# Side work moved to POOL, the last products in halves and a new hand-written order, in a four-layer cross-attention kernel on eight cores

## The chip, the cores and the metric

The kernel runs on all eight NeuronCores of one Trainium2 chip, in two dies of four cores. The batch of 16 is split, two elements to a core, and the cores never talk to each other. The metric is the device time in microseconds of the slowest core. TensorE multiplies matrices into PSUM, VectorE (DVE in the rows), ScalarE (ACT) and GpSimd (POOL) do the elementwise work, SyncE (SP) issues nearly all of the DMAs.

## The reference, cut to what matters

Each batch element has 128 rows `x` of 256 channels and a context of the same shape. Four layers follow one another, the output of one being the input of the next.

```python
# L0: grouped attention, 32 query heads on 8 key heads of 8 channels
q, k, v = x @ Wq + bq, ctx @ Wk + bk, ctx @ Wv + bv
x = layernorm(softmax(q k^T / sqrt(8) + mask) v @ Wo + bo + x) * gamma + beta
# L1: 16 heads along the channels, 256 keys; mean and spread of the values
mean, ex2 = softmax(masked(q k^T)) @ (v, v * v)
std = sqrt(relu(ex2 - mean * mean))
x = (masked_instance_norm(x, mask) * std + mean) * mask
# L2: 16 heads of 16 channels on the normalised context
a = layernorm(ctx) * ln_gamma + ln_beta
x = x + tanh(gate) * (softmax(masked(x Wq^T (a Wk^T)^T / 4)) (a Wv^T)) Wo^T
# L3: token shift, five mixes, a recurrence over the 128 rows, then a channel mix
xn = layernorm(x) * ln1_w + ln1_b;   sx = shifted(xn) - xn
x5 = xn + sx * (maa_stack + tanh((xn + sx * maa_x) @ maa_w1) @ maa_w2)   # k, w, v, r, g
s_t = k_t v_t + w_t s_(t-1);   out_t = r_t (u k_t v_t + s_(t-1))         # 32 heads, 8 x 8 states
x = x + groupnorm(out) * silu(g) @ Wo^T
xn = layernorm(x) * ln2_w + ln2_b;   sx = shifted(xn) - xn
x = x + sigmoid((xn + sx * fmr) Wr^T) * (relu((xn + sx * fmk) Wk^T) ** 2 @ Wv^T)
```

## The kernel before, in words

A core's two batch elements are called lane 0 and lane 1. Each lane owns four of the eight PSUM banks, `bank(0)` to `bank(3)`, and its own SBUF tiles. The weights stay in SBUF. There is no loop over tiles: one lane is one long straight list of steps on each of TensorE, ScalarE, VectorE and POOL, written as a Python generator `sequence(c)` that gives way after every step. What interleaves the two lanes is a string for each engine in `ORDER` (line 63): `0` takes the next step of lane 0, `1` that of lane 1, and `w` on TensorE puts in a filler, one bf16 product of ones into a PSUM area that is free at that point (`keep_warm`, line 838). Engines work through their lists in order, so a step that waits for a semaphore holds up every later step of both lanes on that engine.

The stages of a lane, with the lines that the text speaks of:

- **First attention.** Query and key projections are split into fp16 parts, turned and put side by side. Scores are formed twice, once to read the row maxima off PSUM (`max0` on TensorE, four reductions on VectorE, L1235) and once with the maxima subtracted, for the exponentials (ScalarE, L927). The mask is copied into the PSUM bank before a product is added to it; ScalarE does most of these copies (L849), VectorE some (L1275).
- **The context norm.** VectorE forms its statistics (L1201), POOL the reciprocal root by a power (L1115), VectorE the normalised context `CH` (L1251). TensorE turns it at `cx_t`.
- **Key masks.** VectorE makes the mask columns `KM`, `MK` and copies them into the padded columns of the keys of the second and third attention, `KN1`, `KN2` (L1258 to L1264).
- **Second attention.** Eight max reductions (L1321), 16 exponentials (L979). Beside it the instance norm: the masked input `XM1` (VectorE, L1316), its two sums (ScalarE, L971 and L973), the scalars (POOL, L1124 to L1134), the norm (POOL, L1138 and L1140).
- **Third attention.** Two reductions (L1370), four exponentials (L1009), the product norm (L1382, L1383), the output projection and the residual (L1389).
- **Recurrence layer.** Statistics, root (POOL L1115), normalised rows `XH3` (L1396). They are turned, scaled into `XNT`, and subtracted from themselves shifted by one (L1407). Column 0 of `XNT` is the previous row, copied from `SMALL` (L1400). Then the mix (L1419), five mix products (L729, multiplied out on VectorE at L1426; POOL adds, L1151), projections (L356), and four times a pair of states: TensorE spreads the values (L758), VectorE multiplies (L1444) and scans (L1448), POOL multiplies by the receptance (L1156), TensorE sums (L789). The initial state goes into column 0 of `A3` (L1433). `A3` reuses the memory of the third attention's probabilities.
- **Tail.** Group norm, output product in two parts, of `GB` (L805) and of `YT` (L819), residual `X4` (L1483) and its statistics, root, transposes, shift, the key mix on VectorE (L1489) and the receptance mix on POOL (L1164 to L1166), key, receptance and value products (all L356), and the output (L1498, L1499).

The order of a step inside its lane is the order of the code; the order between the lanes is the string alone. The semaphores of each lane and engine group count in the order of `SIGNALS`.

## Time and profile before

| what | value |
|---|---|
| median of 3 runs | 164.8 us (164.6 to 165.32) |
| the profiled execution, its own time | 164.76 us |
| its span, slowest core | 163.0 us (the cores: 162.4 to 163.0) |
| granted TensorE clock, all cores | 1.000 |
| TensorE busy | 146.1 us, 90%, of it 107 fillers |
| VectorE busy | 116.6 us, 72% |
| ScalarE busy | 87.9 us, 54% |
| POOL busy | 38.3 us, 24% |

A row of a timeline gives the start, the occupied time, the engine, the line, the operation, output and input tiles, shapes and a count of merged instructions; in brackets stands how long the engine had been idle before it and what released it. Occupied times of neighbours overlap, since instructions are pipelined: the next start tells the spacing. An fp32 product shows as two records. Names are shortened to their letters, so `XM` is `XM1`, `PROB` also `A3` and the mixes, `KT` also `XKR`. A granted clock of 1.00 is 2.4 GHz.

### The profile page before, as it was taken

The page shows a single profiled execution, that of the slowest core. Times are in us where ns is not written, and L with a number is a line of the kernel's source. Part 1 is how long each engine was busy: PE and PEld are TensorE (multiplying, and loading weights), DVE is VectorE, ACT ScalarE, POOL GpSimd, SP SyncE. Part 2 cuts the span into 40 slices and gives each one's busy share as a digit, 9 for nine tenths or more (in the row PEclk, how much of TensorE's full clock was granted, in tenths as well). Part 3 has the DMA queues.
Part 4 walks back from the last instruction along what each step waited for, and adds up shares of the span by engine and source line. Part 5 has one row for each costly group of instructions (what it writes and reads, how often), then busy time and mean ns, then how long its engine had stood idle before and what let it go on. Part 6 is the DMA issues. An engine that isn't in the chain of part 4 may idle for free.

```text
span 163.0 us, 3187 instructions; the slowest of 8 cores (162.4 to 163.0 us)
## 1 busy us (share of the span) xinstructions
PE 146.1 (90%) x1263; PEld 94.5 (58%) x1263; DVE 116.6 (72%) x247; ACT 87.9 (54%) x187; POOL 38.3 (24%) x71
## 2 busy tenths in 40 slices
PE   6779888989999989899987969979999999988882
PEld 2456635646644454343534645548898889865571
DVE  5158999764799799950046987376769799987762
ACT  2429799986862356779995625622421705405220
POOL 8501010001000136710000000003444926302550
PEclk9999999999999999999999999999999999999999
DMA  4889999810000000000000000000000000000000
GB/s 151 163 246 239 127 271 296 263 75 2 4 0 0 0 4 0 2 4 0 0 4 0 0 4 0 0 4 4 0 0 0 4 0 0 0 0 4 0 32 32
DMA packets 3749, 7.89 MB, mean 48 GB/s; under 512 B 1075, under 2 KB 2323, under 8 KB 3350
## 3 DMA queue, kind: packets, MB, share of 16 engines
q1 hardware_dynamic: 3444, 7.64, 18.0%
q8 instruction: 10, 0.16, 0.4%
q10 hardware_dynamic: 290, 0.04, 0.1%
q14 instruction: 5, 0.04, 0.1%
HBM read 7.42 MB, written 0.26 MB: 47 GB/s over the span
## 4 chain that ended last, share of the span: by engine, by line
PE 44%; DVE 19%; issue 15%; ACT 11%; DMA 4%; POOL 4%; POOLq 1%; ACTq 0%; DVEq 0%
PE PB L356 9%; PE PB L840 4%; DMA IDH<-in_ident_h 4%; PE PB L572 4%; PE PB L579 4%; DVE NM L1235 3%; PE PB L729 3%; PE PB L380 2%; PE PB L385 2%; ACT PROB L979 2%; PE PB L758 2%; DVE PROB L1444 2%; ACT PROB L927 2%; POOL KT L1164 2%; PE PB L470 1%
## 5 line engine op out<-in xcount | busy, mean ns | idle before, releaser
L840 PE MATMUL PB<-OPEN 128*128 128x512 bf16 (+1 forms) x107 | 28.5, 354 | 1.4 <-DVE OPEN L1175 1.4
L1115 POOL TENSOR_TENSOR RSTD<-VE,NHALF 128x1 f32<-128x1 f32 x6 | 3.7, 609 | 77.0 <-DVE VE L1204 77.0
L979 ACT ACTIVATE PROB<-PB 128x512 f32<-128x512 f32 x32 | 17.2, 603 | 5.0 <-PE PB L572 4.9
L1321 DVE TENSOR_REDUCE NM<-PB 128x4 f32<-128x1024 f32 x16 | 18.6, 1218 | 0.0
L849 ACT ACTIVATE PB<-M 128x512 f32<-128x512 f32 (+1 forms) x18 | 14.0, 788 | 3.9 <-PE PB L392 2.8
L840 PEld LDWEIGHTS PB<-OPEN 128*128 128x128 bf16 x107 | 9.1, 101 | 9.9 <-issue 5.8
L849 ACT ACTIVATE OTT<-PB 128x512 f32<-128x512 f32 (+1 forms) x16 | 8.3, 517 | 8.7 <-PE PB L356 5.7
L356 PE MATMUL PB<-PROB,W 128*128 128x128 f32 (+2 forms) x88 | 12.1, 282 | 0.1
L380 PE MATMUL PB<-IDH,QN 128*128 128x128 f16 x96 | 7.1, 220 | 5.0 <-DVE QN L1210 2.5
L356 PEld LDWEIGHTS PB<-PROB,W 128*128 128x128 f32 (+2 forms) x88 | 10.4, 179 | 1.8 <-DVE PROB L1419 0.6
L1448 DVE TENSOR_TENSOR_SCAN PROB<-WS,PROB 128x512 f32<-128x512 f32 x8 | 10.5, 1308 | 0.3
L927 ACT ACTIVATE PROB<-PB 128x512 f32<-128x512 f32 x16 | 9.3, 598 | 2.0 <-PE PB L462 1.9
L1156 POOL TENSOR_TENSOR PROB<-PROB,OTT 128x512 f32<-128x512 f32 x6 | 8.8, 1480 | 6.6 <-DVE PROB L1448 6.6
L1235 DVE TENSOR_REDUCE NM<-PB 128x8 f32<-128x1024 f32 x8 | 9.5, 1218 | 0.2 <-PE PB L432 0.2
L380 PEld LDWEIGHTS PB<-IDH,QN 128*128 128x128 f16 x96 | 5.6, 98 | 6.9 <-DMA IDH<-in_ident_h 2.1
L572 PE MATMUL PB<-QT,KT 27*128 27x256 f16 x64 | 8.7, 273 | 0.7 <-ACT PROB L979 0.5
L579 PE MATMUL PB<-PROB,V 128*32 128x256 f32 x128 | 8.6, 385 | 0.5 <-ACT PROB L979 0.4
L1151 POOL TENSOR_TENSOR PROB<-PROB,XNT 128x256 f32<-128x256 f32 x8 | 6.8, 869 | 8.5 <-DVE PROB L1426 8.4
L856 ACT ACT_TABLE_LOAD x5 | 6.4, 1283 | 3.2 <-issue 3.1
L758 PE MATMUL PB<-OTT,SEL 128*128 128x256 f32 x32 | 7.9, 380 | 0.0
L789 PE MATMUL PB<-PROB,SEL 128*128 128x256 f32 x32 | 7.9, 379 | 0.0
L1343 DVE RECIPROCAL RS<-PB 128x32 f32<-128x32 f32 x2 | 0.7, 358 | 9.4 <-PE PB L385 9.4
(215 smaller groups left out, 306.3 us busy)
## 6 DMA issues: line engine op xcount, KB each, us to landing
W<-in_wall SPq DMA_DIRECT2D x1, 2272.0 KB
SEL<-in_sel SPq DMA_DIRECT2D x1, 1152.0 KB
W<-in_wall SPq DMA_DIRECT2D x1, 1024.0 KB, 12.7
XC<-in_xc_in SPq DMA_DIRECT2D x2, 256.0 KB, 8.0
FQ<-in_first_q SPq DMA_DIRECT2D x1, 384.0 KB, 4.0
FKV<-in_first_kv SPq DMA_DIRECT2D x1, 256.0 KB, 4.2
M<-in_masks SPq DMA_DIRECT2D x2, 128.0 KB, 6.2
CXT<-in_turned SPq DMA_DIRECT2D x1, 256.0 KB, 5.8
```

Source lines behind the costliest of these rows:

```text
L356: last = mm(dst, lhs[n], weights[n], start=(n == 0 and not biased), stop=(n == len(lhs) - 1 and bias is None))
L380: last = pe.transpose(dst[:, P * n:P * n + P], src[:, P * n:P * n + P], IDH[:, :])
L572: last = mm(bank(u % 2)[:, D * k:D * k + D], KT1[rows_, c, 4 * k + tt_, :], QT[rows_, c, tt_:8:4, :], start=True, stop=True)
L579: last = mm(PB[32 * jj:32 * jj + 32, 4 * c + 2 + tt_ // 2, D * (tt_ % 2):D * (tt_ % 2) + D], V1[:, c, H1 * half + 4 * tt_ + jj, :], PROB[: ...
L758: last = mm(bank(1 + i % 2)[:, D * d:D * d + D], SEL[:, 2 * i + d, :], KV3[c][:, 1, :], start=True, stop=True)
L840: mm(free, OPEN[:, 0:P], OPEN[:, 0:free.shape[-1]], start=True, stop=True)
L849: return act.activation(o, a, ACT.Copy, scale=scale)
L927: act.activation(PROB[:, c, u, :], bank(u % 2), ACT.Exp).then_inc(sem["exp_done0"], 1)
L979: act.activation(PROB[:, c, u % 8, :], bank(u % 2), ACT.Exp).then_inc(sem["exp_done1"], 1)
L1235: dve.tensor_reduce(NM[:, c, :].rearrange("p (k g) -> p g k", g=4)[:, g0:g0 + 2, 4 * half:4 * half + 4], pair(2 - 2 * (n % 2)).rearrange(" ...
L1321: dve.tensor_reduce(NM[:, c, 16 * a + 8 * p:16 * a + 8 * p + 8].rearrange("p (t u) -> p u t", u=4)[:, j0:j0 + 2, :], pair(2 * (n % 2)).rea ...
L1448: dve.tensor_tensor_scan(run, flat(WS[:, c]), run, 0.0, ALU.mult, ALU.add).then_inc(sem["sc3"], 1)
```

## The change

1. POOL takes over, for each lane, the mask columns, the context norm `CH`, the masked input `XM1`, the state column of `A3` and both column copies of `XNT`. New semaphores `mk_set`, `column_set` and `s0_set` tell VectorE.
2. For lane 1 alone the receptance mix goes from POOL to VectorE.
3. The last output product, the residual and its statistics, and the value product and final products are done in two halves of 128 columns. The second half goes to another bank, and the part of `GB` for it becomes a step of its own.
4. The four strings are new. TensorE has 82 fillers instead of 107.

```diff
@@ TensorE @@
-                    mm(bank(2)[:, 0:D], GB[c][:, P * n:P * n + P], wcol("o3", n), start=(n == 0), stop=False)
+                    mm(bank(2)[:, 0:P], GB[c][:, P * n:P * n + P], wcol("o3", n, 0, P), start=(n == 0), stop=False)
...
+                for n in range(NC):
+                    mm(bank(0)[:, 0:P], GB[c][:, P * n:P * n + P], wcol("o3", n, P, D), start=(n == 0), stop=False)
+                yield
                 pe.wait_ge(sem["y3"], at("y3", 1))
-                for n in range(NC):
-                    last = mm(bank(2)[:, 0:D], YT[c][:, n, :], wcol("o3", n), start=False, stop=(n == NC - 1))
-                last.then_inc(sem["y3_o"], 1)
-                yield bank(0)
+                for half, k in enumerate((2, 0)):
+                    for n in range(NC):
+                        last = mm(bank(k)[:, 0:P], YT[c][:, n, :], wcol("o3", n, P * half, P * half + P), start=False, stop=(n == NC - 1))
+                    last.then_inc(sem["y3_o"], 1)
+                yield bank(3)
...
-                pe.wait_ge(sem["xr3"], at("xr3", 1))
+                if c:
+                    pe.wait_ge(sem["xr3_last"], NC)
+                else:
+                    pe.wait_ge(sem["xr3"], at("xr3", 1))
...
-                to_tokens(bank(0)[:, 0:D], "fv3", KK[c]).then_inc(sem["ff2"], 1)
+                for half in range(2):
+                    project(bank(half)[:, 0:P], [KK[c][:, n, :] for n in range(NC)],
+                            [wcol("fv3", n, P * half, P * half + P) for n in range(NC)]).then_inc(sem["ff2"], 1)
@@ POOL @@
+                pool.wait_ge(km_in, 16)
+                pool.tensor_scalar(KM[:, c, :], KMR[:, c, :], 1.0, NEG, ALU.subtract, ALU.mult).then_inc(sem["pool"], 1)
+                pool.tensor_copy(MK[:, c, :], KMR[:, c, :]).then_inc(sem["mk_set"], 1)
...
                 rsqrt(RSTDC[:, c, :], VEC[:, c, :], "c_var", "c_rstd")
+                pool.wait_ge(sem["c_rstd"], at("c_rstd", 1))
+                pool.tensor_scalar(CH[:, c, :], XC[:, c, 1, :], MVC[:, c, 0:1], RSTDC[:, c, :], ALU.subtract, ALU.mult).then_inc(sem["c_hat"], 1)
...
+                pool.wait_ge(sem["x1"], at("x1", 1))
+                pool.wait_ge(sem["mxf"], at("mxf", 1))
+                tt(XM1[:, c, :], X1[:, c, :], MXF[:, c, :], ALU.mult).then_inc(sem["xm1"], 1)
...
+                pool.wait_ge(small_in, 16)
+                pool.tensor_copy(XNT[:, c, :, 0], lane_small(c, NC * S3 + NC, NC)).then_inc(sem["column_set"], 1)
...
+                pool.wait_ge(sem["pv_done2"], 4)
+                pool.tensor_copy(A3[c][:, :, :, 0], lane_small(c, 0, NC * S3).rearrange("p (n d) -> p d n", n=NC)).then_inc(sem["s0_set"], 1)
@@ VectorE (the removed instructions are those named above) @@
-                yield from norm3(X4[:, c, :], 2)
+                for half, k in enumerate((2, 0)):
+                    part = X4[:, c, P * half:P * half + P]
+                    dve.wait_ge(sem["y3_o"], at("y3_o", half + 1))
+                    tt(part, bank(k)[:, 0:P], X3[:, c, P * half:P * half + P], ALU.add).then_inc(sem["x4"], 1)
+                    dve.wait_ge(sem["x4"], at("x4", half + 1))
+                    last = dve.bn_stats(STH[:, c, half, :], part)
...
+                if c:
+                    for n in range(NC):
+                        stt(XKR[c][:, 1, n, :], SX[:, c, n, :], vec("fmr", n), XNT[:, c, n, 1:T + 1], ALU.mult, ALU.add).then_inc(sem["xr3_last"], 1)
+                    yield
...
+                for half in range(2):
+                    part = slice(P * half, P * half + P)
+                    dve.wait_ge(sem["ff2"], at("ff2", half + 1))
+                    then(stt(TR[c][:, part], TR[c][:, part], 1.0, bank(half)[:, 0:P], ALU.add, ALU.mult))
+                    last = stt(OUT[c][:, part], TR[c][:, part], 0.5, X4[:, c, part], ALU.mult, ALU.add)
```

The strings, read out into steps at the places that matter (lane number, then step; `w2` is two fillers). `max` and `mr` are scores for a maximum and its reduction, `s`, `exp` and `p` scores, exponential and product with the values of an attention, `o_t` and `res` the turned result and its projection, `tb` the products turned back, `xn1` the instance norm, `x3` and `x4` residual and statistics, `xh3` the normalised rows, `xxx3`, `mix` and `t53` the mixes, `vd`, `sc` and `sum` the recurrence's spread, scan and sum, `wd`, `v3`, `w3`, `k3`, `r3`, `g3`, `fk`, `fr`, `fv` the projections, `rb3` the group norm's factors, `y3o` the output product:

```
ScalarE before  ... 1:mask0 0:key-side masks 0:kn1 1:mask1 0:exp0.0 0:exp0.1 1:mask2 ...
ScalarE after   ... 0:key-side masks 0:kn1 1:mask0 0:exp0.0 1:mask1 0:exp0.1 1:mask2 ...
VectorE before  0:cstats 1:lo0q 0:mr0.0 0:mr0.1 1:lo0k 1:qt0 0:mr0.2 0:mr0.3 0:nm0 ...
VectorE after   0:cstats 0:mr0.0 0:mr0.1 0:mr0.2 0:mr0.3 1:lo0q 0:nm0 1:lo0k 1:qt0 ...
TensorE before  0:q1 1:p0.1 1:s0.20 0:kt2_t 0:qt1_t 1:s0.21 w2 0:max1.0
TensorE after   0:q1 1:p0.1 1:s0.20 1:s0.21 0:kt2_t 0:qt1_t w2 0:max1.0
TensorE before  0:max1.5 w1 1:o_t0 w3 1:cx_t 0:max1.6 1:res0
TensorE after   0:max1.5 1:o_t0 1:cx_t 1:res0 0:max1.6
ScalarE before  0:exp1.0 to 0:exp1.3, then 1:xsq (the two sums), 0:exp1.4 ...
ScalarE after   0:exp1.0 to 0:exp1.7, then 1:xsq, 0:exp1.8 ...
VectorE before  0:x3 1:on2 0:xh3 0:shift1       TensorE before  1:tb2 1:o_t2 0:xh3_t w1 1:res2 w2 0:xxx3
VectorE after   0:x3 0:xh3 1:on2 0:shift1       TensorE after   1:tb2 w1 0:xh3_t w1 1:o_t2 1:res2 0:xxx3
TensorE before  0:wd 0:v3 1:xxx3 0:w3 0:k3 1:mix0 1:mix1 0:vd0 0:r3 0:vd1 0:vd2 1:mix2
TensorE after   0:wd 0:v3 0:w3 0:k3 0:vd0 0:r3 1:xxx3 0:vd1 0:vd2 1:mix0 0:g3 1:mix1 1:mix2
VectorE before  0:t53.1 0:t53.2 0:A3 1:t53.0 1:t53.1 0:sc0 0:sc1 0:ruk
VectorE after   0:t53.1 0:t53.2 1:shift1 0:sc0 0:sc1 0:ruk 1:t53.0 0:gt 1:t53.1
TensorE before  0:y3o 1:sum3 1:gb 1:gvar w2 0:xh3t2 w2 1:rb3 1:y3o w3 0:fk w4 1:xh3t2 w2 0:fr 0:fv w1 1:fk 1:fr 1:fv
TensorE after   0:y3o 1:sum3 w1 1:gb 1:gvar 0:xh3t2 1:rb3 1:gb2 1:y3o 0:fk 0:fr 1:xh3t2 0:fv 1:fk 1:fr 1:fv
VectorE before  1:x4 0:kkb 1:xh3 1:shift2 and key mix 0:out 1:kkb 1:out
VectorE after   1:x4 in halves 0:kkb 1:xh3 1:shift2 and key mix 1:receptance mix 1:kkb 0:out 1:out
POOL after      1:KM 0:KM 1:root and CH 0:root and CH 0:root 0:XM1 1:root 0:scalars 1:XM1 1:scalars 0:xn1 0:col1 1:xn1 0:root 1:col1 0:A3 1:root 1:A3 0:x5.1 ...
```

## Rows read from the trace of the kernel before

**Rows 1.** Busy time by stretch: length, then each engine's busy time, granted clock, DMA share, GB/s.

```profile
23.30:36.00 12.70, 11.42 (x132) 6.82 (x129) 10.19 (x24) 11.84 (x23) 0.00 (x0) 1.00 0.75 231
...
45.30:61.10 15.80, 15.00 (x125) 7.98 (x121) 14.61 (x25) 6.84 (x16) 2.07 (x8) 1.00 0.00 1
...
88.60:109.50 20.90, 17.12 (x206) 10.43 (x203) 15.32 (x37) 10.49 (x22) 0.56 (x1) 1.00 0.01 2
109.50:146.20 36.70, 36.17 (x227) 31.64 (x228) 31.00 (x56) 11.61 (x34) 16.14 (x15) 1.00 0.00 1
146.20:163.00 16.80, 12.19 (x65) 8.52 (x63) 9.82 (x31) 4.91 (x12) 5.43 (x8) 1.00 0.05 17
```

**Rows 2.** Groups of VectorE by line: count, busy time, mean ns of one.

```profile
L1316 DVE TENSOR_TENSOR XM<-X,MXF 128x256 f32<-128x256 f32 x2 | 0.8, 416 | 0.0
...
L1433 DVE COPY PROB<-SMALL 128x16 f32<-128x16 f32 x2 | 0.7, 342 | 0.0
```

**Rows 3.** Groups of POOL by line.

```profile
L1138 POOL TENSOR_SCALAR XM<-XM,SM 128x256 f32<-128x256 f32 x2 | 2.5, 1229 | 0.0
...
L1140 POOL TENSOR_TENSOR XM<-XM,MXF 128x256 f32<-128x256 f32 x2 | 1.5, 727 | 0.2
```

**Rows 4.** Timeline of ScalarE, first attention.

```profile
21.11 1.03 ACT L849 ACTIVATE PB<-M 128x1024 f32<-128x1024 f32 x1 [0.20 <-PE PB L392]
22.07 0.58 ACT L927 ACTIVATE PROB<-PB 128x512 f32<-128x512 f32 x1
```

**Rows 5.** Timeline of VectorE, second attention's reductions.

```profile
54.34 0.42 DVE L1294 TENSOR_TENSOR XH<-PB,XC 128x256 f32<-128x256 f32 x1 [0.26 <-PE PB L356]
...
61.13 9.21 DVE L1321 TENSOR_REDUCE NM<-PB 128x4 f32<-128x1024 f32 x8
```

**Rows 6.** Timeline of ScalarE, second attention.

```profile
64.59 0.42 ACT L971 ACTIVATE XSQ<-XM 128x256 f32<-128x256 f32 x1
...
65.55 1.07 ACT L979 ACTIVATE PROB<-PB 128x512 f32<-128x512 f32 x2
67.75 2.16 ACT L979 ACTIVATE PROB<-PB 128x512 f32<-128x512 f32 x4 [1.14 <-PE PB L572]
```

**Rows 7.** Timeline of VectorE, end of the third attention.

```profile
106.17 0.26 DVE L1382 RECIPROCAL RS<-PB 128x16 f32<-128x16 f32 x1 [0.70 <-PE PB L385]
...
106.81 0.40 DVE L1396 TENSOR_SCALAR XH<-X,MV,RSTD 128x256 f32<-128x256 f32 x1
```

**Rows 8.** Timeline of TensorE, end of the recurrence.

```profile
144.39 1.13 PE L819 MATMUL PB<-W,V 128*128 128x256 f32 x4 [0.53 <-DVE V L1480]
145.36 1.03 PE L789 MATMUL PB<-PROB,SEL 128*128 128x256 f32 x4
```

**Rows 9.** Timeline of VectorE, before the first scan.

```profile
115.97 0.51 DVE L1433 COPY PROB<-SMALL 128x16 f32<-128x16 f32 x1
...
119.41 0.69 DVE L1426 TENSOR_TENSOR PROB<-PB,SX 128x512 f32<-128x512 f32 x1 [2.34 <-PE PB L729]
```

**Rows 10.** Timeline of VectorE, the tail.

```profile
155.19 0.73 DVE L1489 SCALAR_TENSOR_TENSOR KT<-SX,SMALL,XNT 128x128 f32<-128x128 f32 x2
...
157.44 0.29 DVE L1492 TENSOR_SCALAR KN<-PB 128x128 f32<-128x128 f32 x1 [0.23 <-PE PB L356]
...
160.33 0.42 DVE L1499 SCALAR_TENSOR_TENSOR QN<-KN,X 128x256 f32<-128x256 f32 x1
```

**Rows 11.** Timeline of POOL, the tail.

```profile
155.26 1.46 POOL L1164 TENSOR_SCALAR KT<-SX,SMALL 128x128 f32<-128x128 f32 x2 [2.06 <-DVE SX L1407]
156.80 0.99 POOL L1166 TENSOR_TENSOR KT<-KT,XNT 128x256 f32<-128x256 f32 x1
```

**Rows 12.** Timeline of TensorE, the tail.

```profile
156.34 1.05 PE L356 MATMUL PB<-KT,W 128*128 128x128 f32 x8
157.84 1.13 PE L356 MATMUL PB<-W,KT 128*128 128x256 f32 x4 [0.45 <-POOL KT L1166]
158.81 1.03 PE L356 MATMUL PB<-W,KN 128*128 128x256 f32 x4
```

More of the change, by code:

```diff
@@ L171, in build @@
         ST = sb("ST", [P, B, 6])
+        STH = sb("STH", [P, B, 2, 6])
         MV = sb("MV", [P, B, 2])
@@ L1152, in sequence @@
                     yield
+                pool.wait_ge(sem["sx3"], at("sx3", 1))
+                pool.tensor_copy(XNT[:, c, :, 0], lane_small(c, NC * S3, NC)).then_inc(sem["column_set"], 1)
                 pool.wait_ge(sem["r3"], at("r3", 1))
@@ L1396, in norm3 @@
                     ts(XH3[:, c, :], src, MV[:, c, 0:1], RSTD[:, c, :], ALU.subtract, ALU.mult).then_inc(sem["xh3"], 1)
-                def first_column(col):
-                    then(dve.tensor_copy(XNT[:, c, :, 0], lane_small(c, NC * S3 + NC * col, NC)))
                 def shift(k, w, b, done):
@@ L1431, in sequence @@
                     yield
-                then(dve.tensor_copy(A3[c][:, :, :, 0], lane_small(c, 0, NC * S3).rearrange("p (n d) -> p d n", n=NC)))
-                first_column(0)
-                yield
+                dve.wait_ge(sem["s0_set"], 1)
                 dve.wait_ge(sem["ws3"], at("ws3", 1))
@@ L1481, in sequence @@
                 yield
-                dve.wait_ge(sem["y3_o"], at("y3_o", 1))
-                tt(X4[:, c, :], bank(2)[:, 0:D], X3[:, c, :], ALU.add).then_inc(sem["x4"], 1)
-                dve.wait_ge(sem["x4"], at("x4", 1))
-                yield from norm3(X4[:, c, :], 2)
+                for half, k in enumerate((2, 0)):
[4 more added lines that the diff above has]
+                    last = dve.bn_stats(STH[:, c, half, :], part)
+                then(last)
+                dve.memset(IDLE_DVE[:, 0:1], 0.0)
+                then(dve.bn_aggr(MV[:, c, :], STH[:, c, :, :]))
+                ts(VE[:, c, :], MV[:, c, 1:2], 1e-5, None, ALU.add).then_inc(sem["var3"], 1)
+                yield
+                dve.wait_ge(sem["rstd3"], 2)
+                ts(XH3[:, c, :], X4[:, c, :], MV[:, c, 0:1], RSTD[:, c, :], ALU.subtract, ALU.mult).then_inc(sem["xh3"], 1)
                 yield
@@ L1495, in sequence @@
                 yield
-                dve.wait_ge(sem["ff2"], at("ff2", 1))
                 dve.wait_ge(sem["tr3"], at("tr3", 1))
-                then(stt(TR[c], TR[c], 1.0, bank(0)[:, 0:D], ALU.add, ALU.mult))
-                stt(OUT[c], TR[c], 0.5, X4[:, c, :], ALU.mult, ALU.add).then_inc(sem["done"], 1)
+                for half in range(2):
[3 more added lines that the diff above has]
+                    last = stt(OUT[c][:, part], TR[c][:, part], 0.5, X4[:, c, part], ALU.mult, ALU.add)
+                last.then_inc(sem["done"], 1)
                 yield
```

39 lines of the change are left out of this document (18 added, 21 removed), and 10 rows, old and new, of the table SIGNALS.

## The prediction

> **What bounds the kernel now.** I read the page first, then the busy time by stretch, then the timelines of single engines where two of them meet. No engine is the bound throughout, so the span is cut where the limit changes [rows 1]. From 23.3 to 36.0 us ScalarE is busy 11.84 of 12.70: exponentials of the first attention and the mask copies. From 45.3 to 61.1 VectorE is busy 14.61 of 15.80: max reductions out of PSUM. From 88.6 to 109.5 nobody is full: the two lanes' short steps wait for each other. From 109.5 to 146.2 TensorE is busy 36.17 of 36.70, and little of that is filler, while VectorE has 31.00: the fp32 products of the recurrence. The last 16.8 us are again chains of short steps. An instruction taken from VectorE is worth its time only in the second of these stretches, and in the others only where it stands ahead of the step that ends a wait. The granted clock is 1.00 in all of them.
>
> **The change, part by part, against the profiled execution (164.76 us, span 163.0; the median of the runs shown, 164.8, is 0.04 above it).** No DMA is added, removed or moved, and SP's queue is as it was.
>
> **Work moved to POOL.** Each lane loses on VectorE the key-mask columns, the context norm, the masked input and three small copies. A 128x256 one takes about 0.41 [rows 2]. On POOL the same shape takes 1.23 with two scalars and 0.73 with two tensors [rows 3]. POOL is idle from 23.3 to 36.0 and has 2.07 of 15.80 busy later [rows 1], so the threefold time lies beside other work: the context norm is wanted by transposes more than 10 us later. Its queue is in order. Lane 0's context norm now stands behind lane 1's, lane 1's masked input behind lane 0's instance-norm scalars, and the first columns of the state behind the last product of the third attention. If that cover went, one norm would cost its 1.23. VectorE gets waits for these: ahead of the first product norm of the second attention (mask), of the token-shift difference (first column) and of the first recurrence step (state). Behind each stands the rest of its list, but POOL has the data ready in time, some 60 us for the mask and about one short copy's length for the last two; that is rival A.
>
> **Front, to 36 us: +0.1 (0 to 0.7).** The new order gives lane 0 its four max reductions without lane 1's between them, which would bring its scores forward by about 0.7. But ScalarE copies the same masks. Before, lane 1's second mask copy (1.03) stood ahead of lane 0's first exponential at 22.07 [rows 4]; now it stands behind it and ahead of the second. What is gained ahead of the first is paid before the second, and from there ScalarE's list is the same and nearly full. The removed VectorE work (norm, mask columns) lies beside it: nothing.
>
> **Max reductions, 45 to 61 us: +0.7 (0.3 to 1.1).** Lane 1's masked input, 0.42 [rows 2], stood directly ahead of its eight reductions [rows 5], and goes. The idle 0.26 ahead of lane 1's residual [rows 5] goes too, since its output projection is put ahead of a reduction's scores on TensorE. Lane 0's masked input also goes, but there TensorE now does a scores step of lane 1 ahead of the two transposes that VectorE waits for, which I take to eat it. 0.3 is the lane 1 part alone, 1.1 is all three (0.42 + 0.42 + 0.26).
>
> **Second attention, 61 to 88 us: -0.3 (-1.0 to 0).** Lane 1's two sums over its masked input (from 64.59 to the next exponential at 65.55) lay in ScalarE's slack; 67.75 shows 1.14 idle [rows 6]. They now come after lane 0's eighth exponential, behind which there is less slack. Their whole price is 1.0; I take a third, since part of that 1.14 remains.
>
> **Third attention, 88 to 109.5 us: +0.4 (0 to 0.7).** Lane 0's normalised rows (106.81) stood behind lane 1's reciprocal and product, which waited 0.70 for transposes [rows 7]; the order is turned, which frees 0.64. On TensorE lane 0's transposes pass lane 1's, and two fillers go, but lane 1's output projection still stands ahead of lane 0's mixing, so 0.4 of it arrives.
>
> **Recurrence, 109.5 to 146.2 us: +1.2 (0 to 2.2).** TensorE's work is the same: the GB product (GB is a bias tile) is cut in two of half the columns. The stretch can only lose waits. Visible are 0.53 ahead of lane 0's output product, which VectorE releases [rows 8]. VectorE is late because it sat 2.34 idle before 119.41, where it waited for lane 1's mix products, while lane 0's first recurrence step stood behind [rows 9]. In the new order lane 0's w, k, v and r projections and its first step all go ahead of lane 1's mixing, and VectorE loses the state copy and the column copy (115.97) of both lanes. So its scans start some 2 us earlier and the last sums of lane 1 (145.36 [rows 8]) stop waiting. I take the 0.53 and 0.7 of small gaps at waits. The upper end is VectorE's 2.34 less what the full TensorE leaves unused.
>
> **Tail: +0.8 (0.2 to 1.6).** Counted from 155.19, the start of lane 1's two mixes [rows 10]. Before: POOL forms the second pair of mixes until 157.79 [rows 11], TensorE waits 0.45 for it, does the receptance product from 157.84 and the value product from 158.81 [rows 12], and VectorE ends at 160.75 [rows 10], that is 5.56 after the start. Now: VectorE makes both pairs (2 x 0.73 = 1.46); the first key product starts after the first pair, at 0.83; with 1.0 each for key, receptance and value (the starts 157.84 and 158.81 are 0.97 apart) the value product ends at 3.8. VectorE's last half is two of about 0.3 (128x128 out of PSUM takes 0.29 [rows 10]) with a wait between, so 4.45, and 4.7 if lane 0's four halves stand in its way. The gain is 0.9 to 1.1. Against it: the residual and its statistics in halves are four dependent steps of 0.3 instead of two of 0.42, 0.4 more, as VectorE comes to lane 1's late anyway; for it, POOL is free sooner for lane 1's last root, 0.2. New waits: lane 0's receptance product now stands ahead of lane 1's transposes on TensorE and waits for POOL; lane 1's transposes wait behind it. By my count it just fits. The lower end adds 0.6 for that queue not fitting; the upper has the halves hidden and lane 0's last steps out of the way.
>
> Sum: 0.1 + 0.7 - 0.3 + 0.4 + 1.2 + 0.8 = 2.9, so 164.76 - 2.9 + 0.04 = **161.9 us**. All lower ends give 165.3, all upper ends 158.5.
>
> **Weighed against the Trainium skill.** VectorE's state copy took 0.51 while POOL was adding, and its two uses average 0.34, so the other took 0.17 [rows 2, 9]. The reductions are not slowed: eight take 9.21, 1.15 each [rows 5], with POOL's instance norm [rows 3] beside the first of them. The Trainium skill (SBUF — State Buffer, "Who interferes with whom") says that VectorE and GpSimd share one port pair as an exclusive lock, and that a VectorE instruction with two SBUF inputs stops for a GpSimd instruction that reads SBUF, while a reduce does not. By that rule work moved to POOL can be given back as blocked time on VectorE; the rows agree on the copy and on the reductions.
>
> **The rivals.**
> **A, blocked VectorE (0.12).** POOL's moved copies fall into 104 to 112 us, beside lane 0's shift, difference and mixes on VectorE, which are on the path. Each collision costs up to 0.34 (0.51 - 0.17). Three for each lane make 1.0, so 162.9. For: the rows above; against: POOL can do them while VectorE waits there.
> **B, in-order waits eat the stretches (0.16).** The full TensorE absorbs whatever comes earlier, and new waits cost what the old did: the recurrence gives 0 and the third attention 0. That leaves 1.3, so 163.5. For: 36.17 of 36.70 busy; against: the 2.34 that VectorE sat idle.
> **C, the clock falls in the tail (0.07): slower.** The order has 82 fillers for 107, and of some 15 after 146 us one is left. Without them TensorE, now at 12.19 of 16.80 [rows 1], is idle for nearly half the tail. If the granted clock went from 2.4 to 1.2 GHz there, lane 1's fp32 products would double: output 1.13, key 1.05, receptance 1.13, value 1.03 [rows 8, 12], 4.3 in all, so 166.2. It decides from the point where it falls before lane 1's output product; if it falls only at the key product, 3.2 is lost and the time is 165.1, the same as before. Against: 17.12 of 20.90 busy in the third attention kept 1.00. The Trainium skill (TensorE: Matmul & The Clock Gate, Part 1) says that the throttled clock is the default and that activity releases it, which speaks for this rival; no stretch here shows a fall.
> **D, the change acts only at the end (0.05).** If the upstream stretches net to nothing, only the tail's 0.8 is left: 164.0.
>
> **How the numbers follow.** The forecast has 0.60, within about 160.0 to 163.2. The range takes in A, B and the edge of D, and half of the way to the upper ends: 159.9 to 164.2; outside it lie C and all upper ends together. A measurement tells 0.5%, 0.8 us, from no change: faster is below 164.0, slower above 165.6. Faster is the forecast, A and most of B: 0.78. Same is D, the rest of B and part of C: 0.13. Slower is C and what I do not see: 0.09.
>
> **What would show it.** Right: the first exponential of lane 0 earlier but the second about where it was; lane 1's eight reductions starting near 60 us; lane 0's mixing near 108.5; no VectorE idle time near 2 us at the first scan; receptance and value products of lane 1 back to back; 1.00 throughout. Wrong: a granted clock below 1.00 after 140 us; TensorE idle inside the recurrence; VectorE's differences lengthened beside POOL; lane 1's last transposes waiting behind lane 0's receptance product.

## The result, and the profile after

The changed kernel takes 163.24 us (median of 4 runs, 163.16 to 163.65) against 164.84 for the kernel before on the same chip: a ratio of 0.9898, 95% interval 0.9871 to 0.9926, so 1.0% or 1.6 us faster. The profiled execution took 163.2 us, with a span of 161.4. On some cores of two of the five executions of experiment 11, three of the five of experiment 12, one each of experiments 2 and 8, and all five of experiment 5, TensorE's granted clock was lower for a stretch (0.50 where a trace shows it); traces are read on the other cores, and times are those of the other executions, in experiment 5 of all.

One thing has to be read first, since the stages differ by tenths. Both kernels wait at the start for one transfer:

The timeline of TensorE, the changed kernel, its first transposes:

```profile
9.16 0.62 PE L381 MATMUL PB<-IDH,QN 128*128 128x128 f16 x8 [1.99 <-DMA IDH<-in_ident_h]
```

The kernel before has the same row at 9.00 on its slowest core. Over the eight cores and all traces of this study it starts between 7.72 and 9.37, with no pattern by kernel; behind it the cores of one execution keep together (on the eight cores the kernel before ends 153.93 to 153.96 behind it, the changed one 152.08 to 152.38). So the slowest core is mostly the one whose identity matrix landed last, and stages are compared by their distance from that row, as the median of the eight cores' traces. These medians agree within 0.1 us between executions with the same order:

```
us behind the first transposes            before   after   earlier by
lane 0's residual, first attention         29.32   29.51     -0.19
lane 1's residual, first attention         45.34   44.08     +1.26
lane 1's eight max reductions, start       52.13   51.60     +0.53
lane 1's eight max reductions, end         61.34   61.20     +0.14
third attention's first reduction          82.82   82.68     +0.14
lane 0's token-shift difference            99.37   98.53     +0.84
lane 0's mix inputs, tanh (ScalarE)       101.79  101.33     +0.46
first scan                                112.92  109.65     +3.27
lane 0's bonus product (VectorE)          120.75  119.59     +1.16
fifth scan                                123.96  123.04     +0.92
squares of lane 1's sums                  137.43  136.54     +0.88
tanh of lane 1's receptance               150.02  148.02     +2.00
end                                       153.94  152.23     +1.71
```

The last column is the running gain. Its steps are the stages: front -0.2, reductions +0.7, second attention -0.4, third attention +0.3, recurrence +0.4, tail +0.8.

Busy time by stretch of the changed kernel, with the columns of [rows 1]:

```profile
23.30:36.00 12.70, 12.44 (x141) 7.30 (x139) 9.84 (x17) 12.12 (x24) 3.00 (x3) 1.00 0.74 228
45.30:61.10 15.80, 15.31 (x127) 8.02 (x126) 14.87 (x25) 7.17 (x16) 3.49 (x10) 1.00 0.01 2
88.60:109.50 20.90, 16.00 (x201) 10.07 (x200) 15.11 (x35) 10.60 (x22) 0.85 (x3) 1.00 0.00 1
109.50:146.20 36.70, 36.70 (x240) 32.24 (x238) 31.12 (x57) 12.41 (x35) 16.82 (x19) 1.00 0.01 1
146.20:161.40 15.20, 9.68 (x64) 7.66 (x62) 10.07 (x35) 4.50 (x11) 2.97 (x5) 1.00 0.06 18
```

The granted clock is 1.00 in every stretch, the tail too, with TensorE 9.68 of 15.20 busy. In the recurrence TensorE has no idle time that the trace shows, before it had 0.53.

ScalarE in the first attention, lane 0's first three exponentials (against [rows 4]):

```profile
21.42 0.58 ACT L937 ACTIVATE PROB<-PB 128x512 f32<-128x512 f32 x1
...
23.51 0.59 ACT L937 ACTIVATE PROB<-PB 128x512 f32<-128x512 f32 x1
...
25.48 0.60 ACT L937 ACTIVATE PROB<-PB 128x512 f32<-128x512 f32 x1 [0.22 <-PE PB L463]
```

Counted from the first transposes (9.16 here, 9.00 before), the first is 0.81 earlier than before, the second 0.13 later, and from the third on the list is 0.24 late: what is gained ahead of the first is more than paid back.

VectorE and ScalarE in the second attention (against [rows 5, 6]):

```profile
60.76 6.97 DVE L1341 TENSOR_REDUCE NM<-PB 128x4 f32<-128x1024 f32 x6
68.00 2.36 DVE L1341 TENSOR_REDUCE NM<-PB 128x4 f32<-128x1024 f32 x2 [0.27 <-PE PB L556]
```

```profile
65.91 0.60 ACT L989 ACTIVATE PROB<-PB 128x512 f32<-128x512 f32 x1 [0.32 <-PE PB L573]
67.77 1.09 ACT L989 ACTIVATE PROB<-PB 128x512 f32<-128x512 f32 x2 [1.26 <-PE PB L573]
68.74 0.42 ACT L981 ACTIVATE XSQ<-XM 128x256 f32<-128x256 f32 x1
```

The eight reductions start earlier and then stop after six for a max product of TensorE (L556). On ScalarE lane 0's seventh exponential waits 1.26 for its scores (L573). On TensorE both stand behind lane 0's first probability product (L580). It comes at nearly the same place as in the kernel before, whose row is the last one here:

```profile
66.34 1.07 PE L580 MATMUL PB<-PROB,V 128*32 128x256 f32 x16
67.35 0.28 PE L573 MATMUL PB<-QT,KT 27*128 27x256 f16 x1
67.36 0.28 PE L556 MATMUL PB<-KT,QT 25*128 25x256 f16 x1
```

```profile
66.33 1.07 PE L579 MATMUL PB<-PROB,V 128*32 128x256 f32 x16
```

VectorE in the recurrence (against [rows 9]; L1459 is the decay product, L1463 the scan, L1476 the bonus product, L1482 the last receptance product):

```profile
118.09 0.69 DVE L1459 TENSOR_TENSOR PROB<-PB,OTT 128x508 f32<-128x508 f32 x1 [1.60 <-PE PB L759]
118.82 1.23 DVE L1463 TENSOR_TENSOR_SCAN PROB<-WS,PROB 128x512 f32<-128x512 f32 x1
120.97 0.69 DVE L1459 TENSOR_TENSOR PROB<-PB,OTT 128x508 f32<-128x508 f32 x1 [0.92 <-PE PB L759]
...
128.76 0.42 DVE L1476 TENSOR_TENSOR QN<-OTT,PB 128x256 f32<-128x256 f32 x1 [1.06 <-PE PB L783]
...
129.81 1.78 DVE L1463 TENSOR_TENSOR_SCAN PROB<-WS,PROB 128x512 f32<-128x512 f32 x1
...
143.52 0.68 DVE L1482 TENSOR_TENSOR PROB<-PROB,OTT 128x512 f32<-128x512 f32 x1
144.40 0.29 DVE L1500 TENSOR_TENSOR X<-PB,X 128x128 f32<-128x128 f32 x1 [0.20 <-PE PB L824]
```

The scans do start 3 us earlier, but VectorE's idle time is not gone: it is spread over three waits for TensorE (1.60, 0.92, 1.06). From the bonus product at 128.76 to 144.20 VectorE has no gap that the timeline shows.

TensorE in the tail, lane 1's key, receptance and value products (against [rows 12]):

```profile
155.13 1.16 PE L357 MATMUL PB<-KT,W 128*128 128x128 f32 x8 [0.86 <-DVE KT L1513]
156.12 1.03 PE L357 MATMUL PB<-W,KT 128*128 128x256 f32 x4
157.09 1.13 PE L357 MATMUL PB<-W,KN 128*128 128x128 f32 x8
```

They follow one another without a gap, where before there were 0.45 of waiting for POOL.

### The profile page after: what moved, and what is told of

It reads as the page before. It is cut to its first block, busy times and chain, and to the rows that moved or that the text cites. A ratio compares the mean times of both kernels' runs of the same rounds, so it can differ in the third digit from the quotient of the medians.

```text
span 161.4 us, 3194 instructions; the slowest of 8 cores (160.8 to 161.4 us)
## 1 busy us (share of the span) xinstructions
PE 142.9 (89%) x1262; PEld 94.0 (58%) x1262; DVE 115.5 (72%) x239; ACT 88.6 (55%) x187; POOL 42.5 (26%) x86
## 4 chain that ended last, share of the span: by engine, by line
PE 46%; issue 19%; DVE 15%; ACT 7%; POOL 6%; DMA 4%; ACTq 0%; DVEq 0%; POOLq 0%
PE PB L357 11%; PE PB L759 4%; DMA IDH<-in_ident_h 4%; PE PB L790 4%; PE PB L580 4%; PE PB L573 3%; PE PB L850 3%; PE PB L730 3%; PE PB L381 3%; ACT PROB L989 2%; POOL RSTD L1125 2%; POOL CH L1137 2%; DVE NM L1269 1%; PE PB L386 1%; DVE NM L1341 1%
## 5 line engine op out<-in xcount | busy, mean ns | idle before, releaser
L850 PE MATMUL PB<-OPEN 128*128 128x512 bf16 (+1 forms) x82 | 22.6, 353 | 1.4 <-DVE OPEN L1209 1.4
L850 PEld LDWEIGHTS PB<-OPEN 128*128 128x128 bf16 x82 | 6.9, 101 | 9.8 <-issue 6.2
L1463 DVE TENSOR_TENSOR_SCAN PROB<-WS,PROB 128x512 f32<-128x512 f32 x8 | 10.8, 1354 | 0.3
L1188 POOL TENSOR_TENSOR PROB<-PROB,OTT 128x512 f32<-128x512 f32 x6 | 7.9, 1325 | 9.5 <-DVE PROB L1463 9.5
L580 PE MATMUL PB<-PROB,V 128*32 128x256 f32 x128 | 8.6, 385 | 1.0 <-ACT PROB L989 1.0
L573 PE MATMUL PB<-QT,KT 27*128 27x256 f16 x64 | 8.8, 272 | 0.5 <-ACT PROB L989 0.2
L1181 POOL TENSOR_TENSOR PROB<-PROB,XNT 128x256 f32<-128x256 f32 x8 | 6.9, 876 | 4.1 <-DVE PROB L1443 4.1
L386 PE MATMUL PB<-ID,OTT 128*128 128x128 f32 x40 | 6.2, 282 | 1.6 <-ACT OTT L859 1.6
```

What stands on the lines that cost most here:

```text
L573: last = mm(bank(u % 2)[:, D * k:D * k + D], KT1[rows_, c, 4 * k + tt_, :], QT[rows_, c, tt_:8:4, :], start=True, stop=True)
L580: last = mm(PB[32 * jj:32 * jj + 32, 4 * c + 2 + tt_ // 2, D * (tt_ % 2):D * (tt_ % 2) + D], V1[:, c, H1 * half + 4 * tt_ + jj, :], PROB[: ...
L850: mm(free, OPEN[:, 0:P], OPEN[:, 0:free.shape[-1]], start=True, stop=True)
L1463: dve.tensor_tensor_scan(run, flat(WS[:, c]), run, 0.0, ALU.mult, ALU.add).then_inc(sem["sc3"], 1)
```

## The experiments

Each is the changed kernel with one edit, if nothing else is said; "run 3" means experiment 3. Orders are written as lane:step, with w for a filler. "End" is the end's distance from the first transposes, 152.23 in the changed kernel; a run's time is to be held against 163.24, and its ratio to the kernel before against 0.9898.

**1. The front in the old order.**

```diff
-"pe":  "1ww0wwwwwww00w0000www0101001010www1...   "act": "0000001010010101...   "dve": "000000000101100101...
+"pe":  "1wwwwww0www000w01001w0wwww10100010ww1...   "act": "0001010001001001...   "dve": "000001001100010011...
```

> The changed kernel with the front of before in its order: the orders of TensorE, ScalarE and VectorE up to lane 0's second exponential are put back (lane 0 started first, lane 1's key copy at 19.6 us and not at 20.8), all else stays as changed. The prediction's step gave the front +0.1; the traces read -0.34, because lane 1 starts later. Theory (lane 1's late start costs the front): about 162.9 us, 0.3 below the changed kernel, lane 0's on0 product at 34.7 and the residual at 38.3. Rival (the front's end is set by something else, or the gain is eaten by a later wait): 163.2, no difference.

162.75 us (162.62 to 162.84), ratio 0.9863 (0.9848 to 0.9879); end 151.91. Lane 0's residual comes at 29.29, as in the kernel before (29.32). The front's new order costs 0.2 to 0.3 by the trace, 0.5 by the times. The prediction's +0.1 has the wrong sign.

**2. Lane 0's first scores ahead again.**

```diff
-0:m1_t w 1:max1.0 w 1:max1.1 w w 0:s1.0 0:s1.1 w w w w 1:max1.2
+0:m1_t w w 1:max1.0 1:max1.1 0:s1.0 w w w w 0:s1.1 w w w 1:max1.2
...
```

> The changed kernel with TensorE's order of before between lane 0's transposes of the second attention and its second scores: lane 0's first scores go ahead of lane 1's second max scores again. Theory (the second attention lost 0.4 because lane 0's first scores start at 61.81 and not at 60.94, so that ScalarE's eight exponentials of lane 0 start at 62.24 and not at 61.36): 162.8 to 162.9 us, 0.3 to 0.4 lower; lane 1's reductions end near 70.0. Rival (the prediction's step: the loss comes from lane 1's sums put behind lane 0's exponentials): 163.2, no difference. Third case: lane 1's max scores come later and its reductions with them, 163.4 or more.

163.02 us, ratio 0.9881 (0.9865 to 0.9897); end 152.18. Lane 0's first exponential comes 0.8 earlier than in the changed kernel (52.26 against 53.07), but the seventh at 58.65 against 58.61. The theory falls: the start of ScalarE's list does not bound the stage.

**3. Lane 1's sums back behind the fourth exponential.**

```diff
-0:exp1.3 0:exp1.4 0:exp1.5 0:exp1.6 0:exp1.7 1:xsq 0:exp1.8
+0:exp1.3 1:xsq 0:exp1.4 0:exp1.5 0:exp1.6 0:exp1.7 0:exp1.8
```

> The changed kernel with lane 1's two sums of squares on ScalarE of the second attention back behind lane 0's fourth exponential (in the changed kernel they stand behind the eighth). The prediction's step: the sums' place costs 0.3, so 162.9 us. Theory (the loss is from the scores' order on TensorE, and the sums are not what the next product waits for): 163.2, within 0.1; or up to 0.3 higher, since the sums then stand ahead of four exponentials.

163.09 us, ratio 0.9889 (0.9875 to 0.9902); end 152.21. Nothing, so the prediction's reason for the loss in the second attention falls too.

**4. Lane 1's receptance mix back on POOL.**

```diff
-                if c:
-                    for n in range(NC):
-                        stt(XKR[c][:, 1, n, :], SX[:, c, n, :], vec("fmr", n), ...
-                    yield
```

> The changed kernel with lane 1's last receptance mix (two multiply-adds) back on POOL, as before; all else as changed. Theory (the tail gained 0.87 mostly because lane 1's receptance projection starts at 156.1 and no longer waits for POOL's root and mix): 0.8 to 1.1 higher, 164.0 to 164.3 us, with a wait of TensorE for POOL ahead of the receptance projection and a final projection that starts near 159. Rival (the gain of the tail is from the halves): 163.2, within 0.1.

163.82 us, ratio 0.9928 (0.9915 to 0.9941); end 152.80. So 0.6, less than expected, and by the expected place. TensorE in the tail of this kernel:

```profile
155.27 1.16 PE L357 MATMUL PB<-KT,W 128*128 128x128 f32 x8 [0.98 <-DVE KT L1508]
156.87 1.13 PE L357 MATMUL PB<-W,KT 128*128 128x256 f32 x4 [0.45 <-POOL KT L1195]
157.84 1.05 PE L357 MATMUL PB<-W,KN 128*128 128x128 f32 x8
```

The wait of 0.45 for POOL is that of [rows 12].

**5. Output product and residual whole.**

```diff
-                    mm(bank(2)[:, 0:P], GB[c][:, P * n:P * n + P], wcol("o3", n, 0, P), ...
+                    mm(bank(2)[:, 0:D], GB[c][:, P * n:P * n + P], wcol("o3", n), ...
...
-                for half, k in enumerate((2, 0)):
-                    part = X4[:, c, P * half:P * half + P]
...
+                tt(X4[:, c, :], bank(2)[:, 0:D], X3[:, c, :], ALU.add).then_inc(sem["x4"], 1)
```

> The changed kernel with the output product, the residual and its statistics whole again (one product of 256 columns into one bank, one add, one statistic; the bias product's second half step dropped); the value and final products stay in halves. The halves save TensorE nothing, and in the changed kernel the two halves of lane 1's residual ran back to back (150.23 to 151.35, 1.12 us), so VectorE came to the first half no earlier than to the whole. Theory: 0 to 0.4 lower than the changed kernel, 162.8 to 163.2 us. Rival (the halves carry the tail's gain beside the receptance mix: the residual starts with the first half while TensorE computes the second): 0.2 to 0.4 higher, 163.4 to 163.6.

163.39 us, ratio 0.9913 (0.9898 to 0.9928); end 152.45. The halves are worth some 0.2 (0.15 by the times), not a loss, and the place is another one than either theory named. TensorE of this kernel behind lane 1's last sums, then that of the changed kernel:

```profile
145.50 1.03 PE L806 MATMUL PB<-W,V 128*128 128x256 f32 x4
146.36 0.51 PE L810 MATMUL PB<-SEL,PROB 128*128 128x16 f32 x4
```

```profile
145.73 0.61 PE L806 MATMUL PB<-W,V 128*128 128x128 f32 x4
146.18 0.59 PE L810 MATMUL PB<-SEL,PROB 128*128 128x16 f32 x4
```

Lane 1's bias product stands ahead of the group norm's sums (L810), which are on the path. Whole it takes TensorE 0.86 from start to start, a half 0.45; the other half lies behind the group norm's transposes, where TensorE waits. With the whole product the sums start 0.4 later behind lane 1's last sums, and lane 1's `YT` comes 0.4 later too.

On two of the eight cores the granted clock fell to 0.50 for 3.41 us in the tail of this kernel, which has one filler as well (on core 2 TensorE was busy 1.09 of the 2.00 us from 146 to 148 and the clock was still 1.00; from 150 to 152 it was 0.50). These two cores ended 0.4 to 0.5 later than the other six. All five executions of this kernel have two or three cores with the same mean clock, 0.989, where no core of the changed kernel's four is below 0.996; so its times are not free of the clock, and the 0.2 is that of the six cores. Why the whole product loses the clock and the halves do not was not tried.

**6. 1.7 us of late TensorE work left out.** The bonus product of both lanes and lane 0's bias product; the output lacks these parts.

```diff
-                mm(bank(0)[:, 0:D], SEL[:, 2 * S3, :], BON[c], start=False, stop=False)
...
-                for n in range(NC):
+                for n in range(NC if c else 0):
                     mm(bank(2)[:, 0:P], GB[c][:, P * n:P * n + P], ...
```

> The changed kernel without the bonus product (both lanes) and without lane 0's bias product into the output bank: the bonus and lane 0's bias part of the output are left out, some 1.7 us of fp32 matmuls of the recurrence stretch; VectorE's, ScalarE's and POOL's work stays. Theory (TensorE's own matmuls, back to back from 110.98 to 145.5, set the recurrence's end): 1.2 to 1.7 lower, 161.5 to 162.0 us, last sums of lane 1 near 143. Rival (VectorE's scans and POOL's products set it, as the prediction's step has it): 163.2, within 0.3, with TensorE idle where the products stood.

163.00 us, ratio 0.9887 (0.9868 to 0.9905); end 152.16. The theory falls as it stood: TensorE's work alone does not bound the recurrence throughout. TensorE idles where the products stood, ahead of lane 0's output product, and VectorE has no gap from lane 0's bonus product to the last receptance product:

```profile
143.59 1.16 PE L823 MATMUL PB<-W,V 128*128 128x128 f32 x8 [0.86 <-DVE V L1494]
```

**7. VectorE's bonus products left out.** The bonus is formed from the keys alone, so that part of the output is another.

```diff
-                        for n in range(NC):
-                            last = stt(RUK[:, c, n, :], R3[c][:, P * n:P * n + P], vec("u", n), keys[:, n, :], ...
+                        last = dve.memset(IDLE_DVE[:, 0:1], 0.0)
```

> The changed kernel without VectorE's two bonus products per lane (receptance by bonus weight by key; the sums are taken over the keys instead): some 2 us of VectorE's work of the recurrence left out, TensorE's work unchanged. Theory (TensorE bounds the recurrence): 163.2, within 0.3; the scans start up to 1 us earlier and the last sums of lane 1 stay within 0.3 of 144.65. Rival (VectorE bounds it): 1 to 2 lower, 161.2 to 162.2 us.

162.98 us, ratio 0.9887 (0.9870 to 0.9903); end 151.98. The fifth scan comes 0.4 earlier, the squares of lane 1 only 0.1. Lane 0's bonus product (L1476) comes no earlier than in other runs with this front (119.68, as in runs 5 and 6), though 0.5 of the work left out stood ahead of it. Of the 2 us some 0.2 reaches the end, so VectorE alone does not bound the recurrence either: from there on it now waits four times (0.87, 0.32, 0.18 and 0.46 on core 5), and TensorE shows no gap up to lane 1's last sums.

**8. The recurrence in the old order**, on all four engines.

```diff
-0:vd0 0:r3 1:xxx3 0:vd1 0:vd2 1:mix0 0:g3 1:mix1 1:mix2 0:vd3 1:wd 1:v3 1:w3 0:ruks 1:k3
+1:mix0 1:mix1 0:vd0 0:r3 0:vd1 0:vd2 1:mix2 1:wd 0:g3 1:v3 1:w3 1:k3 0:vd3 0:ruks
...
```

> The changed kernel with the order of before on all four engines in the recurrence (decay chains, scans, products and sums from lane 0's first mix to lane 1's last sums); front, attentions and tail as changed. Prediction's step: the new order is worth 1.2 here, so 164.4 us. Theory (the scans' earlier start is worth little because TensorE's matmuls fill the stretch): 0.3 to 0.5 higher, 163.5 to 163.7 us. Third case: no difference, the recurrence's gain comes from the columns that POOL took over and not from the order.

164.31 us, ratio 0.9970 (0.9960 to 0.9979); end 153.46. So 1.1 to 1.2, the prediction's number and not the theory's. But the squares of lane 1 come at 137.89, 0.46 later than in the kernel before, which has the same order in this stage and enters it 0.4 later: the old order, with the columns now on POOL, makes the stage 0.8 longer. VectorE's scans in this kernel, and POOL's adds (L1181) beside the first:

```profile
122.11 1.74 DVE L1463 TENSOR_TENSOR_SCAN PROB<-WS,PROB 128x512 f32<-128x512 f32 x1
...
127.49 2.27 DVE L1463 TENSOR_TENSOR_SCAN PROB<-WS,PROB 128x512 f32<-128x512 f32 x1
...
131.00 2.15 DVE L1463 TENSOR_TENSOR_SCAN PROB<-WS,PROB 128x512 f32<-128x512 f32 x1
```

```profile
120.30 2.47 POOL L1181 TENSOR_TENSOR PROB<-PROB,XNT 128x256 f32<-128x256 f32 x3 [2.69 <-DVE PROB L1443]
```

And the same in the kernel before:

```profile
121.92 1.22 DVE L1448 TENSOR_TENSOR_SCAN PROB<-WS,PROB 128x512 f32<-128x512 f32 x1
...
127.73 1.22 DVE L1448 TENSOR_TENSOR_SCAN PROB<-WS,PROB 128x512 f32<-128x512 f32 x1
...
130.80 1.53 DVE L1448 TENSOR_TENSOR_SCAN PROB<-WS,PROB 128x512 f32<-128x512 f32 x1
```

```profile
120.18 3.49 POOL L1151 TENSOR_TENSOR PROB<-PROB,XNT 128x256 f32<-128x256 f32 x3 [2.55 <-DVE PROB L1426]
```

The first scan is long where POOL's three adds are short, and the other way round. In the kernel before the scan starts at 112.91 and POOL's third add at 112.93, and the add takes 1.73; here the add starts at 112.67 and the scan at 112.74, and the scan takes 1.74 (core 0, behind the first transposes; an add alone takes 0.73, a scan 1.23). Who starts some hundredths first runs, and the other waits. All eight cores show it so, and the first four scans take 7.4 us in all where they took 5.2. That the columns' move is what shifted these starts is argued: in this stage the two kernels differ also in the halves of `GB`, and no run has the old order with the columns on VectorE.

**9. 0.9 us of early TensorE work left out.** Lane 0's receptance and gate are taken over half of the channels.

```diff
-to_channels(bank(3)[:, 0:D], "r3", X5[c][:, MIX["r"]])
+to_channels(bank(3)[:, 0:D], "r3", X5[c][:, MIX["r"]], NC if c else 1)
...
```

> The changed kernel with lane 0's receptance and gate projections of the recurrence taken over one half of the channels: 8 fp32 matmuls of TensorE, some 0.9 us, are left out ahead of lane 0's bonus sum (128.02 us), so receptance and gate of lane 0 are not the reference's; nothing later is left out. The run without the late 1.7 us of TensorE's work gave nothing, and VectorE runs without a gap from lane 0's bonus product on. Theory (two halves: TensorE's list bounds the recurrence up to lane 0's bonus sum, VectorE's list after it): the bonus product and everything behind it about 0.9 earlier, 162.3 us. Rival (VectorE, or the waits between the engines, bound it throughout): within 0.2 of the changed kernel, 163.0 to 163.2.

162.14 us, ratio 0.9830 (0.9816 to 0.9843); end 151.20. The 0.9 comes through whole (1.0 by the trace). VectorE's bonus product and last receptance product in this kernel, whose first transposes stand at 9.17:

```profile
127.96 0.42 DVE L1476 TENSOR_TENSOR QN<-OTT,PB 128x256 f32<-128x256 f32 x1 [0.54 <-PE PB L783]
...
142.55 0.68 DVE L1482 TENSOR_TENSOR PROB<-PROB,OTT 128x512 f32<-128x512 f32 x1
```

0.80 earlier at the first, 0.97 at the last. So the recurrence has two halves. Up to lane 0's bonus sum TensorE's list sets the pace: 0.9 us less there is 0.8 at the bonus product and 1.0 at the end, and 0.5 less of VectorE there is nothing (run 7). Behind it the lists of VectorE and TensorE are about equally long: 1.7 us less of TensorE there is 0.1 (run 6), 1.5 less of VectorE 0.2 (run 7), and each time the other engine runs without a gap.

**10. Side work back on VectorE**: masked input, first columns, state column.

```diff
-                pool.wait_ge(sem["x1"], at("x1", 1))
-                pool.wait_ge(sem["mxf"], at("mxf", 1))
-                tt(XM1[:, c, :], X1[:, c, :], MXF[:, c, :], ALU.mult).then_inc(sem["xm1"], 1)
...
+                dve.wait_ge(sem["x1"], at("x1", 1))
+                tt(XM1[:, c, :], X1[:, c, :], MXF[:, c, :], ALU.mult).then_inc(sem["xm1"], 1)
```

> The changed kernel with four of the six pieces of side work back on VectorE: the masked input right behind the copy of the queries, as before, and the two first columns and the first state column at the places of before; key-mask columns and context norm stay on POOL. Prediction's step: lane 1's masked input (0.42) alone carries 0.3 of the reductions' gain, and the state columns are part of the recurrence's gain, so 163.5 to 163.9 us. Theory (lane 1's reductions then start 0.34 later but end at the same time, since in the changed kernel they stop 0.27 for a max product that stands behind lane 0's first probability product; the columns fall into idle time of VectorE): 163.1 to 163.3, no difference.

163.24 us, ratio 0.9902 (0.9887 to 0.9917); end 152.47. Lane 1's reductions start 0.36 later (51.96) and end at the same place (61.29, as in other runs with this front), so the masked input's move is worth nothing. The columns show in the trace, 0.2 to 0.3 from lane 0's token-shift difference on, and are too small for the times. The context norm and the key masks stay on POOL here; no run tests their move.

**11. Old front, and the first probability product behind the seventh max product.**

```diff
-1:max1.5 0:p1.0 0:s1.6 1:max1.6 0:s1.7 1:max1.7
+1:max1.5 1:max1.6 0:p1.0 0:s1.6 0:s1.7 1:max1.7
```

> The changed kernel with the front order of before on TensorE, ScalarE and VectorE, and on TensorE lane 0's first probability product of the second attention put behind lane 1's seventh max product. Theory: 0.3 to 0.5 from the front (as the run with the front alone showed), and 0.2 to 0.3 from lane 1's reductions, which no longer stop for that max product: 162.5 us. Rival (lane 0's exponentials come later by what the reductions gain): 162.75, the same as with the front alone.

163.37 us, ratio 0.9908 (0.9893 to 0.9923); end 152.46, 0.55 worse than the front alone. Lane 1's reductions run through and end 0.35 earlier than in run 1, as expected; lane 0's seventh exponential waits 1.90 instead of 1.26,

```profile
67.33 1.09 ACT L989 ACTIVATE PROB<-PB 128x512 f32<-128x512 f32 x2 [1.90 <-PE PB L573]
```

and it and the whole chain behind it come 0.65 later, the end 0.55. So lane 0's exponentials set the second attention, and the reductions have slack.

**12. Old front, and lane 0's seventh and eighth scores ahead of that product.**

```diff
-                products1(0)
+                if c:
+                    products1(0)
...
                 scores1(7)
+                if not c:
+                    products1(0)
```

> The changed kernel with the front order of before on TensorE, ScalarE and VectorE, and, in lane 0's second attention, the seventh and eighth scores put ahead of the first probability product on TensorE (which then stands behind lane 1's seventh max product). In the changed kernel ScalarE waits 1.26 us ahead of lane 0's seventh exponential, whose scores stand behind that product, and everything from there to the third attention keeps the same distance from it. Theory (that wait bounds the second attention, not lane 1's reductions, which ended 0.35 earlier in the run with both edits while everything behind the seventh exponential came 0.65 later): the exponential 1.1 earlier, of which 0.3 to 0.9 arrives at the third attention; 161.9 to 162.5 us, below the 162.75 of the front alone and below both kernels. Rival (ScalarE's chain is set again at the eleventh exponential by the second product): 162.75, within 0.1.

162.44 and 162.47 us, end 151.52, 0.4 below the front alone, 0.3 by the times (the median of all its five runs, 164.71, is above it, so it is not shown to be the better kernel). ScalarE:

```profile
64.93 1.68 ACT L993 ACTIVATE PROB<-PB 128x512 f32<-128x512 f32 x3 [0.32 <-PE PB L573]
...
69.64 1.09 ACT L993 ACTIVATE PROB<-PB 128x512 f32<-128x512 f32 x2 [0.72 <-PE PB L573]
```

The wait of 1.26 is gone and the seventh exponential comes 1.27 earlier than in run 1; 0.30 of it arrives, since a new wait of 0.72 stands ahead of the eleventh, behind the second probability product. The mechanism is as expected, the size at its lower end.

## Why the prediction was right or wrong

Faster was right, and 163.24 lies in the range; the gain is 1.6 where 2.9 was forecast, nearer to rival B's 163.5 than to 161.9. Two of the six terms hit their size by luck, with a cause or parts that were wrong. Point by point:

- **Front, +0.1 forecast, -0.2 measured.** The step saw that ScalarE's list takes back what the first exponential gains. It did not price lane 1, whose first reduction comes 0.4 later because lane 0's four go first. Run 1 shows the cost; whether it comes by that or by ScalarE's list, which is 0.24 late, it does not tell apart.
- **Reductions, +0.7 forecast.** Their start has it (+0.53 after -0.19), but the reason was half wrong and the gain stays there: lane 1's masked input carries none of it to the end (run 10), and the reductions have slack (run 11).
- **Second attention, -0.3 forecast, -0.4 measured: right in size by luck, wrong in cause.** The sums' place costs nothing (run 3). The stage ends when lane 0's exponentials do, and these wait at the seventh for scores behind the first probability product, which stands at 57.33 before and 57.18 after, counted from the first transposes. The earlier reductions were simply not on that path.
- **Third attention, +0.4 forecast, +0.3 measured.** As the step has it: lane 0's difference comes 0.7 earlier, and lane 1's output projection on TensorE takes back half.
- **Recurrence, +1.2 forecast, +0.4 measured: the term that was mis-sized.** The scans started 3.3 earlier, more than the 2 us of the step. But the step counted VectorE's idle 2.34 [rows 9] and TensorE's 0.53 [rows 8] as one chain from the first scan to the last sums. And of its 1.2, the 0.7 "of small gaps at waits" has no row behind it: all of TensorE's idle time in this stretch was 0.53 [rows 1], the same 0.53 as that of [rows 8]. No chain runs that way: the first half is as long as TensorE's list (run 9), so the early scans only wait elsewhere, and the second half is as long as VectorE's list, which is the same as before, and TensorE's, nearly as long (runs 6, 7). What came through is +0.7 from the mix to the bonus product, because that sum stands earlier in TensorE's list; 0.24 of it went again, as much as one scan lost, 1.78 where it took 1.53. The 1.1 to 1.2 of run 8 is no proof of the step: it is counted from the old order with the columns on POOL, which is 0.8 slower in this stage than the kernel before.
- **Tail, +0.8 forecast, +0.8 measured, by luck, out of two wrong sizes.** The receptance mix gives 0.6, not 0.9 to 1.1 (run 4); the halves give some 0.2 where a loss of 0.4 was set (run 5). Their steps do take longer, 1.17 from the first add to the aggregate where the whole took 0.92, but the bias product's second half left the path, which the step did not see. The queue of lane 0's receptance product ahead of lane 1's transposes just fits, as the prediction counts it: the product starts at 151.89, lane 1's normalised rows at 152.47, and the transposes at 152.94, 0.47 behind the rows' start as in the kernel before (153.23 and 153.70).
- **Rivals.** A is real but decides little here: the token-shift difference of lane 1 took 0.91 beside POOL (0.43 before), the scan above 0.24 more, and with masked input and columns back on VectorE the kernel is no faster (run 10). With the old order the stage is 0.8 longer (run 8), most likely by A. B names the right mechanism for the recurrence's first half, not its zero. C did not come in the changed kernel: the clock is 1.00 to the last product on all eight cores. It is not far, though: in run 5 it came on two cores of the trace and cost them 0.4 to 0.5, not the 3.2 to 4.3 of the rival, since it lasted 3.41 us. D is out: +0.88 stood ahead of the tail.

What stays open is why the times of run 1 show 0.5 where its trace shows 0.3 (the intervals of the two ratios, up to 0.9879 and from 0.9871, just overlap); its place in the trace, the front, is not in doubt. The shown best is run 1, the changed kernel with the old front: 162.75 us, 1.4% below the kernel before.

## What to carry to other kernels

An idle time taken away on one engine is a gain only if a chain leads from it to the end of the stage: find out which engine's list sets each half of the stage, by taking out a little work early in it and a little late, from each of the engines that are nearly full, before a wait is priced. When a path is moved earlier, look for the next in-order neighbour on the shared engine (here one probability product on TensorE held both the reductions and the exponentials). And compare executions from a common event behind the transfer that the first work waits for, not from the start.

## What the runs showed of the hardware

- The first transposes, which wait for one 32 KB input, started 7.72 to 9.37 us after the span's start by core and execution, and the end moved with them; behind that the medians of equal orders repeat within 0.1 us.
- Scans of VectorE and adds of POOL, both from SBUF, exclude each other, and the start decides: 0.02 us ahead the scan takes 1.22 and the add 1.73 (kernel before), 0.07 us behind the scan takes 1.74 and the add 0.73 (run 8). The Trainium skill (SBUF — State Buffer, "Who interferes with whom") says of the shared port pair that the order of issue, and not the operation, decides who blocks; these two pairs agree with it.
- TensorE kept its full clock in the tail with 9.68 of 15.20 us busy and almost no fillers on all eight cores of the changed kernel; in run 5 two of eight had a granted clock of 0.50 for 3.41 us of it.
